# Beta weight stored with its row blocks side by side, so that its load has 128 rows of 512 bytes

**Profile.** How to read it: one execution, slowest core, us unless ns; L and a number is a source line. 1 busy time by engine, 2 the same in 40 slices (tenths; PEclk the granted TensorE clock), 3 DMA queues, 4 the chain that set the end, 5 groups by cost and what they waited for, 6 DMA issues and landing times.

```text
span 673.6 us, 14353 instructions; the slowest of 8 cores (663.5 to 673.6 us)
## 1 busy us (share of the span) xinstructions
PE 634.6 (94%) x4832; PEld 310.8 (46%) x4832; DVE 438.0 (65%) x820; ACT 272.0 (40%) x629; POOL 52.9 (8%) x79
## 2 busy tenths in 40 slices
PE   3927997999999999999999999999999999999997
PEld 1303443545455445554454455545445554454553
DVE  6127776766666666676767666676676676766565
ACT  3301434435434454443444444434454443444430
POOL 6032020010000000000000000000000000000000
PEclk9958998999999999999999999999999999999999
DMA  9979979576765556757655666554655765555434
GB/s 196 227 204 160 122 114 208 133 108 125 179 114 154 107 128 127 138 108 126 124 113 116 141 126 127 128 119 98 129 124 128 137 129 111 119 102 95 106 83 110
DMA packets 118278, 88.26 MB, mean 131 GB/s; under 512 B 100544, under 2 KB 100544, under 8 KB 118208
## 3 DMA queue, kind: packets, MB, share of 16 engines
q1 hardware_dynamic: 106800, 58.22, 39.4%
q0 software_dynamic: 11408, 29.14, 26.0%
HBM read 55.12 MB, written 16.78 MB: 107 GB/s over the span
## 4 chain that ended last, share of the span: by engine, by line
PE 82%; DMA 7%; DVE 5%; ACT 2%; issue 2%; POOL 2%; ACTq 0%; DVEq 0%; SPq 0%; POOLq 0%
PE pB L340 56%; PE pB L352 16%; DMA outt<-wfT 6%; PE pB L387 3%; PE pB L367 3%; PE pB L394 2%; DVE ssq L685 1%; PE pS L403 1%; PE pB L299 1%; DVE qh L698 1%; DVE ssk L685 1%; PE pB L332 1%; ACT sq L520 1%; POOL Wv L895 1%; POOL outt L900 0%
## 5 line engine op out<-in xcount | busy, mean ns | idle before, releaser
L352 PE MATMUL pB<-Wo,ctxT 128*128 128x512 bf16 x512 | 115.7, 379 | 1.1 <-ACT ctxT L542 0.9
L340 PE MATMUL pB<-Wq,xnT 128*128 128x512 bf16 x488 | 114.7, 380 | 0.0
L340 PE MATMUL pB<-Wk,xnT 128*128 128x512 bf16 x488 | 110.3, 380 | 0.0
L340 PE MATMUL pB<-Wv,xnT 128*128 128x512 bf16 x472 | 108.3, 383 | 0.2 <-DVE kh L698 0.2
L340 PE MATMUL pB<-Wf,xnT 128*128 128x512 bf16 x472 | 106.7, 379 | 0.0
L520 ACT ACTIVATE sq<-pB 128x512 f32<-128x512 f32 x126 | 74.6, 597 | 59.1 <-PE pB L340 55.9
L731 DVE TENSOR_TENSOR sT<-pB,mask 128x512 bf16<-128x512 f32 x128 | 79.2, 681 | 0.8 <-PE pB L367 0.3
L352 PEld LDWEIGHTS pB<-Wo,ctxT 128*128 128x128 bf16 x512 | 49.8, 98 | 61.1 <-issue 1.7
L685 DVE TENSOR_REDUCE ssq<-sq 128x8 f32<-128x512 f32 x64 | 43.4, 684 | 46.7 <-ACT sq L520 46.7
L340 PEld LDWEIGHTS pB<-Wv,xnT 128*128 128x128 bf16 x472 | 46.5, 99 | 57.1 <-issue 2.6
L340 PEld LDWEIGHTS pB<-Wf,xnT 128*128 128x128 bf16 x472 | 45.7, 98 | 54.6
(11 more groups left out here) (84 smaller groups left out, 557.7 us busy)
## 6 DMA issues: line engine op xcount, KB each, us to landing
xf<-x SPq DMA_DIRECT2D x32, 512.0 KB, 4.3
outt<-x POOLq DMA_DIRECT2D x31, 512.0 KB, 6.3
out<-outt SPq DMA_DIRECT2D x31, 512.0 KB, 2.9
outt<-wfT POOLq DMA_DIRECT2D x8, 512.0 KB, 34.6
Wv<-wv POOLq DMA_DIRECT2D x8, 256.0 KB, 13.3
Wk<-wk POOLq DMA_DIRECT2D x8, 256.0 KB, 16.5
Wq<-wq POOLq DMA_DIRECT2D x8, 256.0 KB, 24.3
Wo<-wo POOLq DMA_DIRECT2D x8, 256.0 KB, 10.2
```

What stands on the lines that cost most here:

```text
L340: ins = pe.matmul(b, slot(xnT, t, XTS, di * 128, di * 128 + 128), W[:, di * D + j * 512:di * D + j * 512 + 512], start=(di == 0), stop=(di ...
L352: ins = pe.matmul(b, slot(ctxT, t, CS, p * 128, p * 128 + 128), Wo[:, p * D + j * 512:p * D + j * 512 + 512], start=(p == 0), stop=(p == P ...
```

**Old kernel.**

| | before |
|---|---|
| median of 3 runs | 674.02 us |
| lowest, highest | 672.54, 787.27 us |
| profiled execution | 675.27 us |
| its span, slowest of 8 cores (core 3) | 673.6 us |
| spans of the cores | 663.5 to 673.6 us |
| TensorE, VectorE, ScalarE, GpSimd busy | 94%, 65%, 40%, 8% |
| software queue (q0): packets, share of 16 engines | 11408, 26.0% |

**Task.**

```python
xn = layernorm(x)                              # x: 16 x 2048 x 1024
q, k, v = xn @ Wq, xn @ Wk, xn @ Wv            # 16 heads of 64
beta = sigmoid(xn @ Wb + bb)                   # Wb: 1024 x 16
q, k = l2norm(q), l2norm(k)                    # per head
scores = tril(q @ k^T * beta)                  # beta of the key's row
attn = (scores @ v) @ Wo
w = sign(weights)                              # +1 where weights >= 0, else -1
ffn = clip((xn @ w^T) * scale + bias, -100, 100)
out = x + attn + ffn
```

**Change tried.** The host passes `Wb` as 128 rows of 8 x 16 values, row p holding rows p, 128 + p, 256 + p, ... of the weight. The load then reads each row in one piece of 512 bytes instead of eight pieces of 64 bytes, and writes the same contents to SBUF. Its place in the queue stays.

```diff
-    wb_hbm = nc.dram_tensor("wb", [D, H], F32, kind="ExternalInput").ap()
+    wb_hbm = nc.dram_tensor("wb", [128, NT * H], F32, kind="ExternalInput").ap()
...
             if i == 0:
-                pool.dma_start(Wb[:, :].rearrange("p (a c) -> p a c", c=H),
-                               wb_hbm.rearrange("(a p) c -> p a c", p=128)).then_inc(wb_landed, 16)
+                pool.dma_start(Wb[:, :], wb_hbm).then_inc(wb_landed, 16)
...
+def beta_blocks(w):
+    return np.ascontiguousarray(w.reshape(NT, 128, H).transpose(1, 0, 2).reshape(128, NT * H))
...
-        wb=np.ascontiguousarray(L0_attn_Wb, dtype=np.float32),
+        wb=beta_blocks(np.asarray(L0_attn_Wb, dtype=np.float32)),
```

More of the change, by code:

```diff
@@ L989, in build_program @@
     return nc
+def beta_blocks(w):
+    return np.ascontiguousarray(w.reshape(NT, 128, H).transpose(1, 0, 2).reshape(128, NT * H))
 def host_layout(m):
     m = dict(m)
+    m["wb"] = beta_blocks(m["wb"])
     m["x"] = np.ascontiguousarray(m["x"].reshape(-1, D))
```

**Forecast.** The prediction took the kernel to be bound by its loads where the change acts, with DMA engines fully busy from 12 to 42 us. Its one counted saving gave 674.0 - 3.5 = 670.5 us, range 665 to 676.

**Outcome.** New time over old: 0.9938, so faster.

The changed kernel takes 0.9938 of the time of before (95% interval 0.9914 to 0.9962), some 4.2 us less. Executions in which the cores of a die ran at a lower clock are left out of every ratio here (three of the first six of the changed kernel, so that their plain median is 682.68 us); the others took 667.2 to 669.1 us, against 670.3 to 674.0 before. The profiled execution took 667.18 us; the cores' spans were 660.0 to 665.5 us.

The account below looks back on a forecast made before the run.

Parts of the forecast that it names:

- the load delays what stands behind it in the queue: GpSimd's DMA queue, 12 to 42 us: the beta load sits ahead of FFN block 1; the change saves about 3.5 us there.
- the gain goes through to the end: After the FFN loads: time won is kept through the PE-bound rest, about 3.5 us; beyond 60 us nothing changes.
- the price was the number of small packets: Beta load in GpSimd's queue: 64 packets per engine cost at most 8 us, eight remain; half of 7 us taken, about 3.5.
- the straggling of one core: Slowest core's first two FFN blocks, signed 17 us apart: argued against full pay, as not Wb's alone; no separate size.
- GpSimd's shorter issue of the load: GpSimd's issue of the beta load: may shorten by under 1 us, inside the same queue time.

**Why the prediction was right on the time, and wrong on the cause.**

VectorE turns each of the eight FFN weight blocks into signs when it has landed (a sign pass), and TensorE needs the signs; the beta load stands in the queue between blocks 0 and 1. The forecast was 3.5 us less, the measured ratio makes it 4.2.

**The main cause.** The eight 64-byte pieces that the old load read for each row lay exactly 8192 bytes apart in HBM, and reads in that step came slowly: 5.1 to 6.8 us passed from the load's first packet to its last on seven cores and 16.5 us on the eighth, against 2.1 to 3.1 us in a step of 9280 bytes. The FFN weight blocks stood behind them in the same queue, and TensorE waited for those blocks, 8.6 us before and 5.0 after (medians of the cores). With the old layout's blocks moved to a step of 9280 bytes, with all 1024 pieces of 64 bytes kept, the kernel took 0.9935 of the time of before (0.9907 to 0.9963), as the changed kernel did (0.9938, 0.9914 to 0.9962). With a step of 8192 in a tensor of the same size it took 1.0 (0.9961 to 1.004), and the load's packets came over 5.3 to 9.6 us again. With 16384 bytes it took 0.9988 (0.9952 to 1.0023), and they came over 4.1 to 6.6 us.

**That the load delays what stands behind it in the queue: right.** From the first to the second FFN sign pass it was 5.8 us before and 2.3 after (medians of the cores), 1.4 without the load. With the old load moved behind FFN block 5 the delay moved too: 6.4 us between passes 5 and 6 in place of 1.5.

**That the gain goes through to the end: right.** The last sign pass came 4.3 us earlier and the spans fell by 4.1 us (medians of the cores). From 60 to 660 us TensorE of the slowest core before was busy 595.3 of 600 us, and nothing there gives the gain back. A wait of up to 1.2 us for K weights appeared on three cores; before, one core had one of 0.7 us.

**That the price was the number of small packets, at half of a mean packet's 0.128 us each: wrong, and the size came out right by chance.** The sum took the load's 1024 packets as work that keeps 16 engines busy. In the packet records each took some 25 ns, 1.6 us per engine in all, and each of the 128 rows after 41 ns, 0.3 us per engine. So the term sized at 3.5 us was 1.3 us of engine time, an estimate from these records. The mean packet of the queue was the wrong scale: it is mostly that of weight rows of 2048 and 4096 bytes written, 0.20 us each on core 3 of before. What cost the time was the wait for late packets, which the sum didn't have. With 1024 packets kept but a row's eight pieces 128 bytes apart in HBM the kernel took 0.9915 (0.9889 to 0.994). The count's own price is at most about what lies between the step of 9280 bytes and the changed kernel: 3.0 against 2.3 us between passes 0 and 1, 17.7 against 17.4 from pass 0 to 7, and nothing that the times can resolve.

The Trainium skill, in DMA: Bandwidth & Descriptors, section Specifications, asks for transfers of at least 512 bytes for line rate. That is the reason one would give for this change, and the runs don't bear it out as the cause here: 64-byte pieces in another step were as fast as the 512-byte rows. The same page, section Latency and other measured facts, has a row on HBM row pitches at large powers of two, for copies between HBM tensors in pieces of 16 KiB: the rates fall as the pitch grows from 512 KiB to 4 MiB and come back with 4 KiB of padding. It calls its explanation by aliasing of HBM channels an inference. The effect here points the same way, at a step of 8 KB, far below those that the page lists, and 1088 bytes of padding were enough.

**That the straggling of one core (17 us between its first two FFN blocks) is not the beta load's alone: not borne out.** There the load's packets trickled in for 16.5 us, and the long gap went with them. With the load issued twice three cores had gaps of 14 us and more; with none, with the 512-byte rows, or with a step of 9280 bytes no core passed 4.1 us, with pieces 128 bytes apart 4.9. These are one profiled execution each, and with a step of 8192 in the larger tensor the worst core had 8.8 us: how often a core straggles so far isn't known.

**That GpSimd's shorter issue of the load lies inside the queue's time: right.** The issue took 0.98 us before and 0.62 in the changed kernel. With the step of 9280 bytes it took 0.98 to 1.27 us, and that kernel was as fast as the changed one.

**What stays open.** Why reads in a step of 8192 bytes, and less so of 16384, come slowly (something in the HBM, or in the DMA engines) no run told. Nor do the packet records name the engine, so whether one engine alone trickled on core 3 isn't shown. With the new layout in HBM, but written to SBUF with gaps so that the load is 1024 packets again, the kernel gained only two thirds of what the change did (0.9957, 0.9937 to 0.9978; the intervals overlap), with 3.7 us between passes 0 and 1 against 3.0 for the step of 9280 bytes, and 18.8 against 17.7 from pass 0 to 7. What its writes cost beyond that wasn't pursued.

**What to carry to other kernels.**

Look at what stands behind a small strided load in its queue: a load of 32 KB cost some 6 us here (0.9912 of the time without it), because seven FFN blocks of 512 KB and the K and Q weights stood behind it. When a load gathers small pieces at a step of 8 or 16 KB, try another step (a little padding, or blocks side by side, on the host) before blaming the size or the number of the pieces; a step of 128 bytes did no harm. A price per packet taken from a queue's mean share says little; compare the packets' own time with the time from the first to the last of them.

**What the runs showed of the hardware.**

- A load of 1024 pieces of 64 bytes in a step of 8192 bytes took 5.1 to 16.5 us from first to last packet beside the other loads; in a step of 9280 bytes 2.1 to 3.1 us, in a step of 16384 bytes 4.1 to 6.6 us. The packets themselves took about 25 ns in each.
- The slow load had a long tail: on one core 972 of 1024 packets in 2 us, the other 52 over 14 us. Its landing, and that of the block behind it, came only with the tail, though some 700 packets of the blocks behind, over five blocks' worth, ran meanwhile.
- Issuing it twice cost 10.7 us in place of 5.8 at the place of the load, but only 2.5 us from the first FFN block to the last (23.6 against 21.2). On one core, where the first two passes lay 11.5 us apart, passes 3 to 7 then followed every 1.4 us with no wait for data.
